# Rows routed to the experts already normalised, by a factor from the variance of z

**Profile.** The page is one execution under the profiler, slowest core; times in us unless marked ns, Lnnn a source line. Parts: engine busy times, 40 slices in busy tenths (PEclk is TensorE's granted clock), DMA queues, the critical chain, the costliest instruction groups (busy, mean ns, idle before and its releaser), DMA issues. The chain is left out here.

```text
span 398.7 us, 13210 instructions
## 1 busy us (share of the span) xinstructions
PE 326.8 (82%) x3364; PEld 243.3 (61%) x3396; DVE 314.7 (79%) x1550; ACT 256.3 (64%) x747; POOL 155.8 (39%) x364
## 2 busy tenths in 40 slices
PE   4568999999999999999999987774099999899930
PEld 3435576676675665665675654452089888888820
DVE  0458799999999999999999988634558888888850
ACT  1435777677687677678678766431139888888830
POOL 5611221441441441451351342121234777667661
PEclk9988999999999999999999999865569999999985
DMA  3121111111233233133133101000211212121100
GB/s 102 52 55 40 29 47 43 46 52 40 53 105 94 57 102 99 50 102 104 47 102 82 42 23 28 8 15 14 81 44 44 60 53 59 48 58 55 40 20 0
DMA packets 36272, 21.90 MB, mean 55 GB/s; under 512 B 5177, under 2 KB 34169, under 8 KB 36234
## 3 DMA queue, kind: packets, MB, share of 16 engines
q1 hardware_dynamic: 33316, 16.91, 16.4%
q0 software_dynamic: 2304, 4.27, 3.2%
q10 hardware_dynamic: 614, 0.28, 0.2%
HBM read 12.37 MB, written 5.39 MB: 45 GB/s over the span
## 5 line engine op out<-in xcount | busy, mean ns | idle before, releaser
L728 DVE MAX8 top<-bank_s 128x8 f32<-128x64 f32 x512 | 69.8, 211 | 7.9 <-PE bank_s L1010 7.9
L553 ACT ACTIVATE p_t<-bank_s 128x1024 f32<-128x1024 f32 x32 | 32.8, 1024 | 37.7 <-PE bank_s L1046 37.7
L686 ACT ACTIVATE h_t<-bank_s,par_t 128x128 f32<-128x128 f32 x160 | 43.6, 381 | 18.6 <-PE bank_s L1243 18.6
L481 POOL DMA_INDIRECT slots<-rows,slot x32 | 31.7, 990 | 56.2 <-DVE slot L870 51.3
L514 POOL DMA_INDIRECT out<-g_out,g_tok x40 | 39.9, 998 | 21.3 <-POOL g_tok L508 10.3
L459 POOL CAST parts<-top 128x16 bf16<-128x16 f32 x32 | 6.5, 202 | 105.3 <-DVE top L728 105.3
L1243 PE MATMUL bank_s<-g_ln_t,w_own 128*128 128x128 f32 x320 | 41.5, 285 | 0.6 <-DVE g_ln_t L985 0.5
L1243 PEld LDWEIGHTS bank_s<-g_ln_t,w_own 128*128 128x128 f32 x320 | 38.9, 199 | 2.5 <-issue 1.6
L734 DVE TENSOR_TENSOR out_of<-bank_s,top 128x1024 bf16<-128x1024 f32 x32 | 39.0, 1217 | 0.4
L1010 PE MATMUL bank_s<-k_diag,qx_t 64*64 64x512 f32 x256 | 36.4, 640 | 3.1 <-DMA k_diag<-kx_t 3.1
L1046 PEld LDWEIGHTS bank_s<-ident,prob 128*128 128x128 f32 x256 | 28.3, 144 | 16.0 <-ACT prob L559 15.6
(11 more groups left out here) (189 smaller groups left out, 789.4 us busy)
## 6 DMA issues: line engine op xcount, KB each, us to landing
k_diag<-kx_t SPq DMA_DIRECT2D x128, 32.0 KB, 2.0
w_sb<-in_L_ffn_w SPq DMA_DIRECT2D x16, 256.0 KB, 2.7
g_in<-slots SPq DMA_DIRECT2D x40, 66.0 KB, 1.8
x_in<-in_x SPq DMA_DIRECT2D x16, 128.0 KB, 2.8
c_in<-in_ctx SPq DMA_DIRECT2D x16, 128.0 KB, 2.1
out<-g_out,g_tok POOLq DMA_INDIRECT x40, 2.2
slots<-rows,slot POOLq DMA_INDIRECT x32, 2.3
b_sb<-in_L_ffn_b SPq DMA_DIRECT2D x8, 64.0 KB, 3.5
```

The lines of the kernel that those rows point to most:

```text
L481: pool.indirect_dma_start(out=slots[:], out_offset=bass.IndirectOffsetOnAxis(ap=slot[:, u:u + 1], axis=0), in_=rows[:, u, :], in_offset=No ...
L553: act.activation(p_t[:, u].rearrange("p j q -> p (j q)"), bank_s[:, 2 * u:2 * u + 2, :].rearrange("p b n -> p (b n)"), ACT.Copy).then_inc( ...
L686: act.activation(h_t[:, u, P * k:P * k + P], bank_s[:, u, P * k:P * k + P], ACT.Relu, bias=b1_t[:, bass.ds(own[u] * FC + k, 1)]).then_inc( ...
L728: last = dve.max(top8[:, u, h, :], bank_s[:, 2 * u + h // (HEADS // 2), SEQ * (h % (HEADS // 2)):SEQ * (h % (HEADS // 2)) + SEQ])
```

**Old kernel.**

| what | value |
|---|---|
| median of 3 runs | 399.86 us |
| profiled execution, its own time | 400.47 us |
| its span in the profile | 398.7 us |
| TensorE busy | 326.8 us (82%) |
| VectorE busy | 314.7 us (79%) |
| ScalarE busy | 256.3 us (64%) |
| GpSimd busy | 155.8 us (39%) |
| `g_norm` on VectorE (line 942) | 40 times, 17.4 us, mean 511 ns |
| first loop at full depth | from about 60 us to 240 us |
| second loop | from about 300 us to 385 us |

**Computes.**

```python
x = _layernorm(x + _L0_attn_ref(x, ...))
x = _layernorm(x + _L0_xattn_ref(x, ctx_1024, ctx_1024, ...))        # z is the argument: x2 = layernorm(z)
x = _layernorm(x + _L0_ffn_ref(x, ...))

def _L0_ffn_ref(input_features, centroids, ln_g, ln_b, w1, b1, w2, b2):
    x = input_features.reshape(-1, D)
    aff = x @ centroids.T
    eid = jnp.argmax(aff, axis=-1)
    alpha = jax.nn.sigmoid(jnp.sum(x * centroids[eid], axis=-1, keepdims=True))
    mu = jnp.mean(x, axis=-1, keepdims=True)
    var = jnp.mean((x - mu) ** 2, axis=-1, keepdims=True)
    xn = (x - mu) * jax.lax.rsqrt(var + EPS)
    xln = xn * ln_g[eid] + ln_b[eid]
    for e in range(E):
        h = jax.nn.relu(xln @ w1[e] + b1[e])
        ffn = ffn + onehot[:, e:e + 1] * (h @ w2[e] + b2[e])
    return x + alpha * ffn        # the outer call adds x again: 2 x + alpha * ffn
```

**Modification.** Rows are written to `slots` already normalised a second time. With v the variance of z, the second norm of `x2` is (z - mean) / sqrt(v (1 + eps) + eps^2), so one factor of z replaces both norms: ScalarE computes the logarithm of that, and the logarithm of v + eps; half their difference, exponentiated, is `back`, by which `x2` is had from the row. The statistics of `x2` on VectorE, the copy of `x2` into `rows` on ScalarE and their deviation are gone; VectorE writes the normalised rows straight into one of two `rows` buffers. GpSimd forms the difference of the logarithms, the column `TWICE` (2 times `back`) and the affinity times `back` for the gate. In the second loop `g_norm` is gone: TensorE transposes the loaded rows, and GpSimd multiplies them by `TWICE` in place of adding them to themselves. The core of the diff, without most declarations:

```diff
 ROW = D + 4
-GATE, TOK, MEAN, RSTD = D, D + 1, D + 2, D + 3
+GATE, TOK, TWICE = D, D + 1, D + 2
 EPAIRS = TILES // 2
...
         s_t = sb("s_t", [P, 2, P])
-        stats = sb("stats", [P, 4, 2, 6])
+        stats = sb("stats", [P, 3, 2, 6])
         mv = sb("mv", [P, 3, 2, 2])
...
         rstd = sb("rstd", [P, 3, 2])
+        ln_ratio = sb("ln_ratio", [P, 2])
+        back = sb("back", [P, 2])
         att_w = sb("att_w", [P, 2, D])
...
         z = sb("z", [P, 2, D])
-        x2 = sb("x2", [P, 2, D])
-        rows = sb("rows", [P, 2, ROW])
+        rows = sb("rows", [P, 2, 2, ROW])
...
         aff8 = sb("aff8", [P, 2, 8])
+        aff_x2 = sb("aff_x2", [P, 2])
         aff_at = sb("aff_at", [P, 2, 8], U32)
...
         place_own = sb("place_own", [P, 2, EXPERTS])
-        slot = sb("slot", [P, 2], U32)
+        slot = sb("slot", [P, 2, 2], U32)
         filled = sb("filled", [P, EXPERTS])
...
                     sp.wait_ge(padded, 16 * (EXPERTS + 1))
-                    sp.wait_ge(scattered, 16 * 2 * PAIRS)
+                    for q in range(2):
+                        sp.wait_ge(scattered[q], 16 * PAIRS)
                 for u in range(2):
...
-                    after_alone(sp, (norm_done[u], n - 1),
+                    after_alone(sp, (gt_ps[u], n - 1),
                                     (res_done[u], n - 1), also=[rows_at[u]])
...
                                    pattern=[[1, P]], channel_multiplier=-1).then_inc(s_rank, 1)
+                pool.memset(rows[:], 0.0)
                 pool.iota(expert_no_i[:], pattern=[[1, EXPERTS]], base=0, channel_multiplier=0).then_inc(s_iota, 1)
...
                     pool.wait_ge(s_half, 3)
+                if on[5]:
+                    after_alone(pool, (back_done, p[5]),
+                                      (lnv_done[3], p[5] + 1))
+                    pool.tensor_tensor(ln_ratio[:], lnv[:, 2, :], lnv[:, 3, :], ALU.subtract).then_inc(ratio_done, 1)
                 if on[6]:
...
                     after_alone(pool, (row_done, 2 * p[6] + 2),
-                                      (rowx_done, p[6] + 1),
-                                      (rstd_done[3], p[6] + 1),
+                                      (twice_done, p[6] + 1),
                                       (slot_done, p[6] + 1))
                     for u in range(2):
-                        pool.indirect_dma_start(out=slots[:], out_offset=bass.IndirectOffsetOnAxis(ap=slot[:, u:u + 1], axis=0),
-                                                in_=rows[:, u, :], in_offset=None).then_inc(scattered, 16)
+                        pool.indirect_dma_start(out=slots[:], out_offset=bass.IndirectOffsetOnAxis(ap=slot[:, odd, u:u + 1], axis=0),
+                                                in_=rows[:, odd, u, :], in_offset=None).then_inc(scattered[odd], 16)
                 if on[2]:
...
                                        bo_sb[:].unsqueeze(1).to_broadcast([P, 2, D]), ALU.add).then_inc(x1bo_done, 1)
+                if on[5]:
+                    after_alone(pool, (x2_done, p[5] + 1),
+                                      (back_done, p[5] + 1))
+                    pool.tensor_scalar(rows[:, 1 - odd, :, TWICE], back[:], 2.0, None, ALU.mult).then_inc(twice_done, 1)
                 if on[1]:
...
                     split(0)
+                if on[5]:
+                    after_alone(pool, (gate_e_done, p[5]),
+                                      (back_done, p[5] + 1),
+                                      (aff_done, p[5] + 1))
+                    pool.tensor_tensor(aff_x2[:], aff8[:, :, 0], back[:], ALU.mult).then_inc(affx_done, 1)
                 if on[3]:
...
-                        pool.tensor_tensor(g_two[:, odd, u, :], g_in[:, odd, u, 0:D], g_in[:, odd, u, 0:D], ALU.add)
+                        pool.tensor_scalar(g_two[:, odd, u, :], g_in[:, odd, u, 0:D], g_in[:, odd, u, TWICE:TWICE + 1], None,
+                                           ALU.mult)
                         pool.tensor_copy(g_cols[:, odd, u, :], g_in[:, odd, u, D:ROW]).then_inc(res_done[u], 1)
...
                     exponential(1, p[4])
+                if on[5]:
+                    after(act, twice_done, p[5])
+                    act.wait_ge(ratio_done, p[5] + 1)
+                    act.activation(back[:], ln_ratio[:], ACT.Exp, scale=0.5).then_inc(back_done, 1)
                 if on[4]:
...
                 if on[5]:
-                    act.wait_ge(aff_done, p[5] + 1)
-                    act.activation(gate_e[:], aff8[:, :, 0], ACT.Exp, scale=-1.0).then_inc(gate_e_done, 1)
+                    act.wait_ge(affx_done, p[5] + 1)
+                    act.activation(gate_e[:], aff_x2[:], ACT.Exp, scale=-1.0).then_inc(gate_e_done, 1)
                 if on[3]:
...
                     act.activation(qx_t[:, odd], bank_b[:, PAIR:2 * PAIR], ACT.Identity, bias=x_bias[:, 0:1]).then_inc(qx_done, 1)
-                if on[5]:
-                    after(act, scattered, 16 * 2 * p[5])
-                    act.wait_ge(x2_done, p[5] + 1)
-                    act.activation(rows[:, :, 0:D], x2[:], ACT.Copy).then_inc(rowx_done, 1)
                 if on[3]:
...
                     act.activation(o_t[:], bank_b[:, 0:PAIR], ACT.Copy).then_inc(ot_done, 1)
-                if on[5]:
-                    deviation(3, p[5], rows[:, :, RSTD], rows[:, :, RSTD])
                 if on[0]:
...
                 if on[4]:
-                    deviation(2, p[4], mv[:, 2, :, 1], rstd[:, 2, :])
+                    act.wait_ge(mv_done[2], p[4] + 1)
+                    act.activation(lnv[:, 2, :], mv[:, 2, :, 1], ACT.Ln, scale=1.0 + EPS, bias=EPS * EPS).then_inc(lnv_done[2], 1)
+                    after(act, ratio_done, p[4])
+                    act.activation(lnv[:, 3, :], mv[:, 2, :, 1], ACT.Ln, bias=EPS).then_inc(lnv_done[3], 1)
+                    act.wait_ge(lnv_done[2], p[4] + 1)
+                    act.activation(rstd[:, 2, :], lnv[:, 2, :], ACT.Exp, scale=-0.5).then_inc(rstd_done[2], 1)
                 if on[1]:
...
                     dve.wait_ge(s_iota, 9)
-                    for u in range(2):
-                        dve.tensor_scalar_add(rows[:, u, TOK:TOK + 1], row_no[:], float(P * u - PAIR)).then_inc(s_iota, 1)
+                    for q in range(2):
+                        for u in range(2):
+                            dve.tensor_scalar_add(rows[:, q, u, TOK:TOK + 1], row_no[:], float(P * u + PAIR * q - 2 * PAIR))\
+                                .then_inc(s_iota, 1)
                 if nth(i, 5):
-                    dve.wait_ge(s_iota, 11)
-                if on[5]:
-                    after_alone(dve, (x2_done, p[5] + 1))
-                    gather(3, x2)
+                    dve.wait_ge(s_iota, 13)
                 if on[3]:
...
                     last.then_inc(y1_done, 1)
-                if on[5]:
-                    after_alone(dve, (scattered, 16 * 2 * p[5]))
-                    aggregate(3, p[5], rows[:, :, MEAN:RSTD + 1])
                 if on[1]:
...
                                       filled[:].unsqueeze(1).to_broadcast([P, 2, EXPERTS]), ALU.add).then_inc(place_done, 1)
-                    dve.tensor_scalar_add(rows[:, :, TOK], rows[:, :, TOK], float(PAIR)).then_inc(row_done, 1)
+                    dve.tensor_scalar_add(rows[:, 1 - odd, :, TOK], rows[:, 1 - odd, :, TOK], float(2 * PAIR)).then_inc(row_done, 1)
                     dve.wait_ge(place_done, p[5] + 1)
...
                     dve.wait_ge(gate_d_done, p[5] + 1)
-                    dve.reciprocal(rows[:, :, GATE], gate_d[:]).then_inc(row_done, 1)
+                    dve.reciprocal(rows[:, 1 - odd, :, GATE], gate_d[:]).then_inc(row_done, 1)
                 if on[5]:
...
                     with nc.allow_low_precision(reason="row numbers: whole, summed in float32, below 2**24"):
-                        dve.tensor_reduce(out=slot[:], in_=place_own[:], op=ALU.add, axis=AX.X).then_inc(slot_done, 1)
-                if on[4]:
-                    after(dve, x2t_ps, p[4])
-                    after(dve, rowx_done, p[4])
-                    normalise(2, p[4], z, x2, x2_done)
+                        dve.tensor_reduce(out=slot[:, 1 - odd], in_=place_own[:], op=ALU.add, axis=AX.X).then_inc(slot_done, 1)
+                if on[4]:
+                    after(dve, scattered[odd], 32 * (p[4] >> 1))
+                    normalise(2, p[4], z, rows[:, odd], x2_done)
                 if on[1]:
...
                 a, c, d = i, i - 2, i - 3
-                if scale:
-                    for u in range(2):
-                        after(dve, gt_ps[u], a)
-                        dve.wait_ge(g_arrived[odd][u], 16 * ((a >> 1) + 1))
-                        dve.tensor_scalar(g_norm[:, u, :], g_in[:, odd, u, 0:D], g_in[:, odd, u, MEAN:MEAN + 1],
-                                          g_in[:, odd, u, RSTD:RSTD + 1], ALU.subtract, ALU.mult).then_inc(norm_done[u], 1)
                 if result:
...
                     for u in range(2):
```

(25 more changed lines are left out.)

**Effect.** The kernel now needs 1.4% more time.

| | before | after |
|---|---|---|
| median time | 400.14 us (399.15 to 400.57, 4 runs) | 405.86 us (404.34 to 407.59, 4 runs) |
| ratio of after to before, with its 95% interval | | 1.014 (1.0099 to 1.0181) |
| time of the profiled execution | 400.47 us | 404.34 us |
| its span | 398.7 us | 402.6 us |
| TensorE busy | 326.8 us | 325.4 us |

The change makes the kernel slower by 5.7 us or 1.4%, which is clear of the noise. VectorE is relieved of 22.2 us and ScalarE of 7.5 us; GpSimd gets 18.5 us more. Read from the two traces by the starts of marked instructions, the profiled executions (402.6 against 398.7 us) part as follows.

The account below looks back on a forecast made before the run. It took nearly full VectorE and TensorE to bound the routing part, and TensorE's loop, with VectorE lengthening every second turn, the expert part: 399.9 - 6 - 4 = 390 us; predicted 390.5 us, range 384 to 396.5 us.

Parts of the forecast that it names:

- 6 us from the first loop: Routing part: taking the third statistics off VectorE gains 0.4 us in each of about 16 turns, 6 us.
- 4 us from the expert loop: Expert part: removing g_norm brings all turns to about 4.45 us, 0.2 us for each of 20 turns, 4 us.
- forecast 0.4 us less a turn: Routing part: of 0.72 us taken off VectorE per turn, 0.4 us counted as gain, since TensorE stays nearly full.
- the one from busy time to turn length: Routing part: VectorE busy 75.87 and TensorE 75.91 of 80 us, so relieving VectorE shortens the turn, by 0.4 us.
- forecast 0.2 us less a turn: Expert part: without g_norm VectorE stops setting the longer of alternating 4.45 and 4.84 us turns; 0.2 us for each turn.
- a turn is a loop on TensorE: Expert part: TensorE's own order sets the turn, about 4.45 us; VectorE's g_norm lengthens every second one to 4.84 us.
- The way to the other side that was named: Gate's longer way holds ScalarE's large exponential 0.8 us in each of 16 turns: 13 us back, 403 us; slower 0.07.

**Why the prediction was wrong.**

It forecast 390.5 us, 6 us from the first loop and 4 us from the expert loop. The kernel took 405.86 us instead of 400.14 us. The main cause is that GpSimd's chain in program order holds both loops, and the change took work off VectorE and put some on GpSimd: in the first loop, where this lengthened the chain, each turn grew by 0.3 us, 3.4 us over the twelve turns up to its end.

**First loop, forecast 0.4 us less a turn; 0.3 us more came.** The step that failed is the one from busy time to turn length: VectorE and TensorE were each busy 95% of a stretch, and from this it was read that a lighter VectorE shortens the turn. But a turn went round through GpSimd, which is busy only 31% of that stretch: the row numbers, two scatters of 1.0 us each, two additions of 0.73 us, the split of the top values, TensorE's transposition of them. The change put a difference of logarithms, which waits for ScalarE, ahead of the scatters, and a small product behind them. The scatters started 0.29 us later after the row numbers, and the product took 0.2 us. From 100 to 240 us TensorE's weight loads waited 5.4 us for the split, where they had waited 3.6 us. Turns went from 14.80 to 15.10 us. With these two operations elsewhere, and all else of the change in place, turns were 14.82 us and the time 402.64 us, or 1.0049 of the kernel before, in place of 1.014. Not all of that gain in time need be theirs: two kernels with these operations in place and other edits in the expert loop, measured in the same series, had turns of 15.09 us and took 404.08 and 403.60 us. The run with both operations elsewhere has nearly all of VectorE's relief (only the small difference of logarithms is added there), and its turns are no shorter than before: the relief was worth nothing there, though the run doesn't part it from the added logarithm of 206 ns on ScalarE. With the scatters later in GpSimd's turn as well, turns were 14.57 us, with TensorE busy 77.18 of 80 us, where it had been 75.91 us before the change. That the scatters' place held the first loop is shown on the changed code only; for the kernel before it is inferred from the same order and the same length of turn.

**Expert loop, forecast 0.2 us less a turn; nothing came.** The step that failed is "a turn is a loop on TensorE". Its uneven turns were taken for its own limit, with VectorE's `g_norm`, its normalisation of the loaded rows, as what lengthened every second one. They were the shape of a wait. GpSimd writes the token numbers only once the scatters of the turn before have landed. From the start of the second scatter to the token numbers it is 2.45 us, then 0.85 us to the first scatter of the turn and 1.3 us to the second: 4.6 us, the whole turn. These are its lines in the kernel before (start us, us, idle before):

```profile
355.41 0.97 POOL L514 DMA_INDIRECT out<-g_out,g_tok  x1 [0.30 <-issue]
...
357.27 0.18 POOL L524 COPY g_cols<-g_in 128x4 f32<-128x4 f32 x1
357.86 0.18 POOL L508 CAST g_tok<-g_cols 128x2 uint32<-128x2 f32 x1 [0.41 <-POOL g_cols L524]
358.71 1.01 POOL L514 DMA_INDIRECT out<-g_out,g_tok  x1 [0.67 <-POOL g_tok L508]
360.02 0.97 POOL L514 DMA_INDIRECT out<-g_out,g_tok  x1 [0.30 <-issue]
```

Idle time of 0.41 us stands ahead of `g_tok`, put down to GpSimd's own copy, which had ended at 357.45; what ended it was the landing of a scatter that started at 355.41. By the Trainium skill, page Perfetto Trace Analysis, section "DMA Instruction — SWDGE (GPSIMD)", the end of such an instruction in the profile is the end of descriptor generation and not of the data's movement. This case agrees: the rows show 0.97 us, the median landing is 2.2 us. Without `g_norm` alone, the kernel before kept turns of 4.62 us; it took 400.06 us against 401.41 us beside it, a ratio of 0.9966 (0.9931 to 1.0), which is hardly told from no change. With the product off GpSimd they were 4.59 us, with the shorter addition 4.62 us. With the token numbers alone written after the turn's scatters, the kernel before fell to turns of 4.44 us and to 395.30 us against 400.44 us: the one move that shows what held this loop. It took the landing and the 0.85 us behind it out of the chain together.

**What took its price besides.** The expert loop of the changed kernel has one turn of 6.42 us, 1.7 us too long: the second scatter's start is 4.22 us ahead of the token numbers. In that time a packet of the instruction queue runs. The profile of the kernel before has no such turn, but that of the kernel before without `g_norm` has one of 6.29 us, so it needs none of the work that the change put on GpSimd. Of the 3.9 us between the two spans, 2.6 us are the first loop's, 1.5 us come back between the loops, and 2.8 us go in the expert loop, most of them there. Some 1.2 us of the 1.5 us belong to the one profiled execution of the kernel before, whose granted clock was 0.61 from 252 to 256 us, where it was 1.00 in the kernel without `g_norm`. That the instruction load causes the stretched turn rests only on their coincidence in the traces (below); no run took it away.

**The way to the other side that was named.** It was that the gate's longer way, VectorE to GpSimd to ScalarE, would hold the large exponential. That didn't happen: in the turns read, the exponential waited 0.23 us for TensorE before and after. The loss came through GpSimd all the same, but by the order of its queue and at 0.3 us a turn, not the 0.8 us that were named.

**What to carry to other kernels.**

An engine that is 95% busy need not be what a loop waits for, and one that is 31% busy can be; follow one turn round, through the waits in program order, before an engine's relief is counted as gain. A scatter's row in the timeline ends when it has been issued: where a buffer is written again after its landing, look for the landing, and move the write to where the landing has long happened. Work moved onto the engine that issues the scatters can be paid in the length of the turn, even if its mean share of the span is small; where it runs while a landing is awaited it costs nothing. Here 0.5 us more cost 0.3 us a turn in the first loop, and 0.4 us more stayed hidden in the expert loop. And read a time lost or won in one trace against a second trace of the same code: 1.2 us between these two were one execution's clock.

**What the runs showed of the hardware.**

- On GpSimd the product of 128x128 float32 values with one value for each partition takes 619 ns, the addition of the same tile to itself 407 ns. On VectorE the same product took 279 ns, less than half of GpSimd's. By the Trainium skill, page GPSIMD Engine Reference, section "Engine selection", GpSimd is about twice as slow as VectorE for elementwise operations with two inputs and roughly at line rate with one. The traces here differ from that for the product, which reads one tile and one value for each partition, and the measurement decides. The 0.2 us each were hidden behind the landing of the scatters. Once that was off the chain, turns were 4.57 us with the product and 4.44 us with the addition and `g_norm`; those two kernels differ in more than this, so that the product makes the difference is not shown.
- A scatter of 128 rows lands 2.1 to 2.3 us after its issue in most turns and 3.6 to 4.1 us after it in one turn of five kernels. In each of the five traces with such a stretched landing (3.8 to 4.3 us to the token numbers), a packet of 16 KB of an instruction queue runs during it, for 1.1 to 1.5 us; in the kernel before the packet of the same loop is over before a second scatter starts, no landing takes more than 2.9 us and no turn is stretched. They coincide in all; the cause was not tried alone. The longest landing of the kernel with scatters to `slots` and token numbers both moved later is 3.4 us, also beside such a packet; its longest turn is 4.84 us.
- TensorE's granted clock can fall for a few microseconds in one execution and not in another of the same code: from 252 to 256 us it was 0.61 in the kernel before and 1.00 in the kernel before without `g_norm`, which has the same first loop. It cost 1.2 us.
